# A two-layer block with conditioned norms on eight cores: reordering the TensorE program around the first query and key projection

**Profiler page.** One profiled execution on the slowest core, in us unless ns is written; L12 is line 12 of the kernel. 1 busy time (PEld: TensorE's weight loads), 2 busy tenths in 40 slices (PEclk: granted clock), 3 DMA queues, 4 the chain that ended last, 5 costly groups with the idle time before them and its releaser, 6 DMA issues.

```text
span 107.8 us, 2202 instructions; the slowest of 8 cores (104.8 to 107.8 us)
## 1 busy us (share of the span) xinstructions
PE 101.9 (95%) x788; PEld 87.1 (81%) x788; DVE 80.9 (75%) x203; ACT 67.3 (62%) x132; POOL 46.3 (43%) x71
## 2 busy tenths in 40 slices
PE   5999999999999999999799989999989999999990
PEld 5997998768998787977577666867767999999980
DVE  1849577989989988697689879898872994759611
ACT  4927530964698976699979977559669750355100
POOL 7703309343661883689140831995710084200000
PEclk9999589999999999999999999999999999999999
DMA  2999995094000000000000000000000000020011
GB/s 68 238 244 297 357 368 182 0 271 122 0 0 0 6 3 0 0 3 0 6 0 0 0 0 6 0 0 0 3 6 0 0 0 0 6 97 0 0 49 49
DMA packets 4544, 6.42 MB, mean 60 GB/s; under 512 B 689, under 2 KB 3124, under 8 KB 4534
## 3 DMA queue, kind: packets, MB, share of 16 engines
q1 hardware_dynamic: 4496, 6.27, 19.2%
q0 software_dynamic: 32, 0.01, 0.1%
q10 hardware_dynamic: 6, 0.00, 0.0%
HBM read 5.76 MB, written 0.52 MB: 58 GB/s over the span
## 4 chain that ended last, share of the span: by engine, by line
PE 81%; ACT 9%; DVE 4%; issue 3%; POOL 0%; ACTq 0%; POOLq 0%
PE s L975 40%; PE mb L975 24%; PE po L975 8%; PE s L1053 3%; ACT prob L530 3%; PE mb L1104 3%; DVE tok_q L804 1%; DVE h_parts L749 1%; ACT stk_q L518 1%; ACT wq L518 1%; ACT apart L518 1%; PE mb L1053 1%; PE mb L993 1%; ACT w_hi L495 1%; ACT stk_q L535 1%
## 5 line engine op out<-in xcount | busy, mean ns | idle before, releaser
L804 DVE TENSOR_REDUCE tok_q<-s 128x2 fp32r<-128x512 f32 x32 | 21.7, 688 | 3.5 <-PE s L975 3.0
L530 ACT ACTIVATE prob<-s 128x512 f32<-128x512 f32 x32 | 17.5, 600 | 4.3 <-PE s L975 4.2
L975 PE MATMUL s<-ones_r 128*128 128x256 f32 x62 | 13.3, 371 | 1.1 <-POOL ones_r L311 1.1
L975 PE MATMUL s<-h_parts,w_hi 128*128 128x256 f32 x64 | 12.5, 286 | 0.5 <-DVE h_parts L749 0.5
L975 PEld LDWEIGHTS s<-ones_r 128*128 128x128 f32 x62 | 11.2, 264 | 1.7 <-POOL ones_r L311 1.1
L975 PE MATMUL s<-apart,stk_q 128*128 128x256 f32 x48 | 10.4, 302 | 0.8 <-ACT apart L518 0.5
L975 PEld LDWEIGHTS s<-h_parts,w_hi 128*128 128x128 f32 x64 | 10.2, 189 | 1.2 <-DVE h_parts L749 0.7
L614 ACT ACTIVATE prob<-s,vec 128x256 f32<-128x256 f32 x16 | 7.1, 470 | 5.2 <-PE s L975 5.2
L975 PE MATMUL po<-prob,val 128*32 128x256 f32 x128 | 9.8, 390 | 0.0
L975 PEld LDWEIGHTS s<-apart,stk_q 128*128 128x128 f32 x48 | 7.4, 189 | 2.9 <-issue 1.6
L975 PE MATMUL mb<-w_hi,stk_q 128*128 128x256 f32 x32 | 9.1, 283 | 0.0
(11 more groups left out here) (190 smaller groups left out, 265.3 us busy)
## 6 DMA issues: line engine op xcount, KB each, us to landing
ada_both<-in_ada SPq DMA_DIRECT2D x2, 512.0 KB, 7.8
w_raw<-in_w SPq DMA_DIRECT2D x1, 1024.0 KB, 10.8
wp_both<-in_w SPq DMA_DIRECT2D x1, 1024.0 KB, 6.0
prob<-in_wqkv SPq DMA_DIRECT2D x1, 768.0 KB, 8.7
wp_both<-in_wproj_t SPq DMA_DIRECT2D x1, 512.0 KB, 4.2
X<-in_x SPq DMA_DIRECT2D x2, 256.0 KB, 7.4
rows<-in_rows_late SPq DMA_DIRECT2D x1, 384.0 KB, 8.1
prob<-in_wo SPq DMA_DIRECT2D x1, 256.0 KB, 7.7
```

Source lines behind the costliest of these rows:

```text
L530: nc.scalar.activation(prob[:, G % 2, h], score_bank(G, h), ACT.Exp, scale=1.0 / float(np.sqrt(HD))).then_inc(exped, 1)
L804: v.tensor_reduce(tok_q[:, b, :, head, ROW_MAX:ROW_MAX + 1], s1[:, h % 2], AX.X, ALU.max, negate=True).then_inc(maxed, 1)
L975: return nc.tensor.matmul(o, lhs, rhs, start=start, stop=stop, skip_group_check=True)
```

**Timings so far.**

| | before |
|---|---|
| median device time | 109.66 us |
| profiled execution, its own time | 109.64 us |
| its span on the slowest core (core 2) | 107.8 us |
| spans of the eight cores | 104.8 to 107.8 us |
| PE / DVE / ACT / POOL busy | 95% / 75% / 62% / 43% |
| granted clock from 11 to 13 us, cores 1, 2, 3, 5 | 0.50 |
| the same, cores 0, 4, 6, 7 | 1.00 |
| chain of waits from 0.6 to 45 us | PE nearly throughout |
| values of sequence 0 on PE | from 24.94 to 26.45 us |
| second half of embedding 1 on PE | from 19.57 to 20.55 us |
| from the 8 fillers before the second half of embedding 0 to the input transposes | 10.52 to 18.24 us on core 2, 9.23 to 15.46 us on core 0 |
| eight of these fillers at full clock (core 0) | 9.23 to 10.28 us |
| the six fillers before the second norm's transposes, and the start of those | 74.96 us, 75.68 us |

**Computes.**

```python
# x (16, 256, 256), c = cond (16, 256); all float32
emb = quantised(c) @ ternary(w_proj).T + b_proj
scale, shift = split(emb, 2)
x = rmsnorm(x) * (1 + scale) + shift                       # layer 0

h = layer_norm(x) * (1 + scale1) + shift1                  # from c @ ada1_w + b
q, k, v = h @ wq + bq, h @ wk + bk, h @ wv + bv            # 16 heads of 16
q, k = rotary(q), rotary(k)
x = x + softmax(q @ k.T / 4, masked) @ v @ wo + bo
h = layer_norm(x) * (1 + scale2) + shift2                  # from c @ ada2_w + b
x = x + gelu(h @ ff_w1 + b1) @ ff_w2 + b2
```

**Modification.** The second half of embedding 1, the first half of the second modulation and the first two stacks move: they stand behind the query and key projection and ahead of the values. Fillers change in number: more before embedding 0 (condition 4 to 8, rows 1 to 2), fewer after it (ada 8 to 5, affine 3 to 0, turn2 6 to 3, hidden 5 to 2), and none around the second modulation and the stacks. The lower part of the query and key bias is made by ScalarE and GpSimd, not by VectorE. ScalarE rounds the two halves of the weights in reverse order and clears `wq` between the two tiles' upper parts. GpSimd waits for the first GELU before it adds the last bias row.

```diff
-WARM = {"start": 26, "sum": 2, "condition": 4, "rows": 1, "ada": 8, "turn": 10, "affine": 3, "modulation": 2, "stacks": 3, "turn2": 6, "hidden": 5}
+WARM = {"start": 26, "sum": 2, "condition": 8, "rows": 2, "ada": 5, "turn": 10, "affine": 0, "modulation": 2, "stacks": 2, "turn2": 3, "hidden": 2}
 # SyncE
             load_x(0)
+            sp.dma_start(vec[:], vecs).then_inc(ld["vec"], 16)
             load_ada(0, ada1_in)
-            sp.dma_start(vec[:], vecs).then_inc(ld["vec"], 16)
 # GpSimd
             inverse_rms(0)
+            pool.wait_ge(brow_chosen, 1)
+            pool.wait_ge(scaled, NT)
+            gp.tensor_tensor(brow_r[:, brow_qk], rot[0:BIAS_ROWS, 0, 0], brow[:, brow_qk], ALU.add).then_inc(brow_qk_ready, 1)
             inverse_std(0, 0, mv_ready, rstd_ready)
...
                 split_mix(p)
+            pool.wait_ge(g_ready, 1)
             add_row(0, R_F2, xh2_ready, b2_added)
 # ScalarE
             nc.scalar.copy(brow_r[:, brow_qk], brow[:, brow_qk]).then_inc(brow_rounded, 1)
-            for k in range(KD):
+            act.wait_ge(brow_rounded, 2)
+            act.wait_ge(row_chosen, 2)
+            nc.scalar.activation(rot[0:BIAS_ROWS, 0, 0], brow_r[:, brow_qk].bitcast(F32), ACT.Copy, scale=lower_row[:]).then_inc(brow_chosen, 1)
+            for k in range(KD)[::-1]:
                 upper_weight("qkv", k)
...
+            upper(0, 0)
             act.wait_ge(emb_done, 2 * NB)
             zero(wq[:].rearrange("p k n -> p (k n)"))
-            for t in range(NT):
-                upper(0, t)
+            upper(0, 1)
             stack(0, range(4))
 # VectorE
             def lower_qk(k):
-                dve.wait_ge(w_upper["qkv"], k + 1)
+                dve.wait_ge(w_upper["qkv"], KD - k)
...
             affine(0, 0)
-            lower_bias(2, brow_qk)
             scale_x(1)
 # TensorE
                         if b == 0 and t == 0:
-                            pe.wait_ge(brow_ready, 2)
+                            pe.wait_ge(brow_qk_ready, 1)
...
-                    keep_warm(WARM["modulation"], mb[2][:, 1] if n else s2[:, 1, 1])
+                    if n == 0:
+                        keep_warm(WARM["modulation"])
...
-            embedding(1)
+            embedding(1, range(1))
             keep_warm(WARM["affine"])
             project_qk(0, 0)
             project_qk(0, 1)
+            embedding(1, range(1, 2))
+            modulation(1, mb[1][:, 0], range(KD))
+            stack(0, range(1))
+            stack(0, range(1, 2))
             project_v(0)
-            modulation(1, mb[1][:, 0], range(KD))
-            keep_warm(WARM["stacks"], mb[2][:, 1])
-            stack(0, range(1))
-            keep_warm(WARM["stacks"], mb[2][:, 1])
-            stack(0, range(1, 2))
-            keep_warm(WARM["stacks"], mb[2][:, 1])
             stack(0, range(2, 4))
             modulation(1, mb[1][:, 0], range(KD, 2 * KD))
             scores_for_max(0, 0)
```

More of the change, by code:

```diff
@@ L179, in build @@
         masks_ready, brow_rounded, brow_ready = sem("masks_ready"), sem("brow_rounded"), sem("brow_ready")
+        brow_chosen, brow_qk_ready = sem("brow_chosen"), sem("brow_qk_ready")
         squared, rin_s, rin_ready, gained, scaled, x1_ready = (
@@ L491, in upper_weight @@
             def upper_weight(n, piece):
-                if piece == 0:
+                if piece == (KD - 1 if n == "qkv" else 0):
                     act.wait_ge(ld["w" + n], 16)
@@ L528, in exp @@
                     act.wait_ge(wqk_lower, KD)
-                    act.wait_ge(brow_ready, 2)
+                    act.wait_ge(brow_qk_ready, 1)
                 nc.scalar.activation(prob[:, G % 2, h], score_bank(G, h), ACT.Exp, scale=1.0 / float(np.sqrt(HD))).then_inc(exped, 1)
```

**Predicted.** The prediction took TensorE to carry the chain of waits, partly with fillers and work not yet needed. Terms: 109.66 - 1.6 + 0.2 - 1.2 = 107.06 us; with a possible clock gain it predicted 106.9 us, 105.0 to 108.4 us.

**Outcome.** The edit saved 3.3% of the run time.

The median went from 109.53 us (now of four executions) to 106.16 us (105.97 to 106.42); the ratio is 0.967, with a 95% interval of 0.959 to 0.975. Executions that stand well above the others of their kernel, or in which one die ran longer than the other at a lower clock, stay in the medians but are left out of ratios, verdicts and the figures for the slowest core. The profiled execution after took 106.3 us; its span was 104.5 us on the slowest core (core 7) and 103.4 to 104.5 us over the cores.

The account below looks back on a forecast made before the run.

Parts of the forecast that it names:

- The projection freed of fillers and of half an embedding: First projection matmul on TensorE, without half of embedding 1 and three fillers ahead: starts near 19.95 us, 1.05 us earlier.
- The bias row off VectorE, so that the rotation can follow: Rotation on VectorE, with 0.73 us of bias work in front gone: at 22.5 us instead of 23.50 us.
- The first scores 1.6 us sooner, and all of it kept: First scores on TensorE: from 32.01 to about 30.4 us, a gain of 1.6 us expected to reach the end.
- Two stacks ahead of the values as a cause: First two stacks no longer wait for 1.5 us of values and some ten fillers; second from 28.98 to about 26.5 us.
- The early fillers at 0.2 us: Net two more fillers ahead of embedding 0's second half: a cost of some 0.2 us, since eight take 1.05 us.
- The second norm at 1.2 us: Second norm: some 0.3 us from three fewer fillers, 0.9 us from holding back GpSimd's row; 1.2 us together.
- The clock, named as up to 1.5 us and not in the sum: Extra early fillers may keep some cores from the half clock at 11 to 13 us, worth up to 1.5 us.
- The way to slower, half clock at 24 to 30 us or at the second norm for want of fillers: Waits there pull the clock to half, 1.5 us each time; about 110.5 us; chance of slower 0.05.

Follow-up runs that it names:

- The new order alone: Against the kernel after: early fillers and second norm's fillers at their old numbers, no GpSimd wait for the first GELU; 108.21 us, ratio 0.988.

**Why the prediction held in its time, and which of its terms missed.**

The forecast was 106.9 us, from 105.0 to 108.4 us; 106.16 us was measured, a ratio of 0.967 (0.959 to 0.975). The main cause of the gain is two delays on TensorE's path that the change took away, worth 2.3 us together on a core that keeps its clock. One stood ahead of the first scores: fillers (matmuls whose output nobody reads) and half an embedding in front of the first query and key projection, and more fillers behind the stacks (the transposes of rotated queries and keys that the scores read). The other stood at the second norm, where VectorE made the lower features while GpSimd added a bias row; the change holds this row back until the first GELU. The whole change with the early fillers (those around the first embedding) put back to their old numbers took cores at full clock from a span of 105.5 to 103.2 us. The new order alone took them to 104.2 us (-1.3), the row held back on GpSimd alone to 104.5 us (-1.0). The early fillers then cost such a core 0.4 us (103.6 us with the whole change). The slowest core, which sets the time, was nevertheless 0.9 us shorter with them, 104.35 against 105.25 us in the median. The size of this is uncertain, as two of the four executions without them were as short as with them.

- **The projection freed of fillers and of half an embedding: right.** The forecast said 1.05 us. On a core at full clock the projection stood 2.77 us behind the input transposes and stands 1.69 us behind them now: 1.08 us.
- **The bias row off VectorE, so that the rotation can follow: right as far as the trace shows.** Counted from the input transposes, the rotation came 1.19 us sooner (5.26 to 4.07 us); the forecast said 1.0 us. After the change VectorE is busy almost without a gap until the rotation, so the 0.73 us of the bias row would have delayed it. That is read from the trace; no run moved the bias row alone.
- **The first scores 1.6 us sooner, and all of it kept: too much.** They came 1.76 us sooner, but the transposes behind them then waited for VectorE's norm of sequence 1 (0.81 instead of 0.48 us), and 1.43 us were left; the end got 1.3 us.
- **Two stacks ahead of the values as a cause: wrong.** The forecast freed the first two stacks of a wait for 1.5 us of values and some ten fillers, so that the second would come 2.5 us sooner. It did, by 2.58 us (from 10.74 to 8.16 us behind the input transposes), but that bought nothing. With the values put back ahead of the first two stacks, cores at full clock stayed at 103.6 us and the time was 106.39 us. The last of the four stacks came 10.51 us behind the input transposes, against 10.53 us, because its operand from GpSimd sets it and not the values. The 1.76 us of the first scores are, on core 0, 1.08 us of the projection, 0.11 us more at the rotation, nothing from there to the last operand (6.4 us in both kernels), and 0.55 us behind it: the scores followed its end after 1.54 us instead of 2.09 us. In that last piece four fillers (0.64 us) are gone; no run took them out alone.
- **The early fillers at 0.2 us: mis-sized.** At the forecast's own price of 1.05 us for eight, the two more would be 0.26 us. On core 0 the fillers added ahead cost 0.70 us and those taken away behind gave 0.35 us, so 0.35 us were lost; alone they took cores at full clock from 105.5 to 105.9 us.
- **The second norm at 1.2 us: the size near, one term wrong.** The forecast split it in 0.3 us by shorter fillers and 0.9 us by the held row. The held row alone took cores at full clock from 105.5 to 104.5 us, and adding the shorter fillers left them at 104.5 us. VectorE's two lower features went from 1.73 to 0.76 us once GpSimd's addition (1.34 us, begun 0.22 us ahead of them) was gone. The Trainium skill, "SBUF — State Buffer", section "Who interferes with whom", says that a VectorE instruction with two SBUF inputs contends with a GpSimd instruction that reads SBUF, that the port pair they share is an exclusive lock, and that the order of issue decides who blocks. The trace agrees: the first feature, issued behind the addition, took 1.40 us instead of 0.42 us and ended 0.28 us after it, and the second took 0.41 us. The shorter fillers bought nothing because VectorE's cast ended only 0.15 us after GpSimd's split of the mix, with either number of fillers 2.56 us after they began.
- **The clock, named as up to 1.5 us and not in the sum: it came in part.** The sum of the terms was 107.06 us, 2.6 us below the kernel before; cores at full clock gained 1.9 us (105.5 to 103.6 us). The rest is the slowest core's: 1.4 us of the median, or 1.1 us by its span (107.4 to 104.35 us). In the profiled execution before, the cores that started last were those whose clock fell; after, the cores that started last kept it. With the early fillers alone the time fell by 0.5% (0.2 to 0.8%), so they explain part of this by themselves. How much of the rest is the share of cores that happen to fall in one execution stays open. That the time came so near the forecast is in part luck: the work gave less than the sum of its terms, and the clock, which the sum left out, made it up.
- **The way to slower, half clock at 24 to 30 us or at the second norm for want of fillers:** no core of the profiled execution after, nor of those of the six variants, showed a fall in either place.

**What to carry to other kernels.**

Fillers on the matrix engine hide the wait behind them: read what the real work behind a filler needs and when that is ready, and cut only where it is ready sooner; where another engine sets it, the cut gives nothing. Before an order of two pieces is credited, exchange the two alone. A GpSimd instruction that nobody waits for may still hold up VectorE on the critical chain, so hold it back by a wait on something later: here one line gave 1.0 us.

**What the runs showed of the hardware.**

The granted clock fell to 0.50, which is 1.2 GHz, for some 3.4 us at a time (once for twice as long), on single cores of an execution, and in most cases at one of two places, 9 to 14 us or 14 to 18 us after the start. Half of the cores that fell early fell once more at 16 to 23 us, and some cores fell again at the very end of the span, where little is left to do. Answers for three stretches on one core (the columns are the stretch, its length, the busy us and instructions of PE, PE's weight loads, DVE, ACT and POOL, then the granted clock, DMA share, GB/s); before, core 2:

```profile
9.00:12.00 3.00, 3.00 (x15) 2.40 (x15) 2.68 (x7) 1.49 (x7) 1.78 (x2) 0.77 1.01 319
12.00:14.00 2.00, 2.00 (x9) 1.55 (x9) 0.64 (x3) 2.00 (x5) 0.00 (x0) 0.50 1.04 377
14.00:18.00 4.00, 4.00 (x34) 3.90 (x34) 3.15 (x16) 0.30 (x2) 1.74 (x5) 0.99 0.91 305
```

and after, core 7:

```profile
9.00:12.00 3.00, 3.00 (x20) 2.28 (x18) 2.61 (x6) 1.60 (x3) 1.78 (x2) 1.00 1.01 306
12.00:14.00 2.00, 2.00 (x18) 2.00 (x18) 1.89 (x11) 1.87 (x4) 1.26 (x1) 1.00 1.02 307
14.00:18.00 4.00, 4.00 (x23) 4.00 (x23) 2.06 (x8) 0.51 (x4) 3.53 (x13) 0.57 0.94 189
```

On core 2 before, the fall came at about 10.6 us, after sums of one column, transposes of two columns, seven fillers and the matmuls of the first half of the embedding, in the eight fillers behind these. On core 7 after, it came at about 14.4 us, in the first modulation's matmuls of two columns with two fillers between them. The two kernels and six variants with parts of the change were profiled once each, on eight cores. With the old numbers of early fillers (those around the first embedding) 9 of 40 cores fell at 9 to 14 us, with the new ones 1 of 24, and that one had waited 1.01 us for its first sum. At 14 to 18 us alone, 5 of 40 and 7 of 24 fell. The Trainium skill, "TensorE: Matmul & The Clock Gate", section "What's actually happening", says that only the half and the full rate occur; the rows agree, since what lies between 0.50 and 1.00 is a stretch that holds both.

Which cores fell went with the start of their first weight sums. Of the seven cores with the old early fillers whose sums came at 6.79 to 6.82 us, all fell at 9 to 14 us; of the six with the new ones, none did. All falls at 14 to 18 us alone, with either number, were on cores whose sums came at 5.60 to 6.41 us. From the sums to the transposes of sequence 1 an early fall cost 1.6 us in the kernel before (25.58 against 23.98 us, cores 1 and 0), and a late one 1.2 us in the kernel after (24.10 against 22.90 us, cores 7 and 0). So with the new early fillers the cores that start last kept their clock, the one that waited apart, and the falls that were left hit cores with time to spare and cost less. That such falls became more frequent by these fillers is not shown by 5 of 40 and 7 of 24.

The granted clock read 1.00 in the first 6 us too, although the 26 first fillers took 4.6 to 5.9 us, 0.18 to 0.23 us each, against 0.13 us later (eight in 1.05 us). In this case that column alone does not tell the matrix engine's speed at the start.
